# Scanning folded rows in quarters, and moving the edge checks to the end of the stage

**Trace summary.** How to read it: one execution, slowest core, us unless ns; L and a number is a source line. 1 busy time by engine, 2 the same in 40 slices (tenths; PEclk the granted TensorE clock), 3 DMA queues, 4 the chain that set the end, 5 groups by cost and what they waited for, 6 DMA issues and landing times. The chain is left out here.

```text
span 1964.0 us, 24838 instructions
## 1 busy us (share of the span) xinstructions
PE 1714.9 (87%) x6018; PEld 1046.5 (53%) x6018; DVE 1595.8 (81%) x4486; ACT 1249.6 (64%) x1712; POOL 1191.4 (61%) x1015
## 2 busy tenths in 40 slices
PE   6996899999999999999999999748877978663998
PEld 5883355555555555555555555434333535433777
DVE  4662799999999999999999999868999999525112
ACT  1336888888888888888888888317766666321000
POOL 1332778878887888888877778742254747500710
PEclk9998899999999999999999999869999999866899
DMA  4676888998898888888899888324332411130476
GB/s 117 197 242 227 318 332 340 347 346 344 341 345 333 336 340 340 342 338 344 341 345 349 344 345 342 103 76 147 119 128 77 150 52 60 61 109 1 136 197 182
DMA packets 137019, 468.08 MB, mean 238 GB/s; under 512 B 26168, under 2 KB 87647, under 8 KB 128374
## 3 DMA queue, kind: packets, MB, share of 16 engines
q1 hardware_dynamic: 89426, 361.93, 48.9%
q0 software_dynamic: 38256, 96.42, 15.2%
q10 hardware_dynamic: 9216, 8.39, 1.2%
HBM read 436.53 MB, written 52.04 MB: 249 GB/s over the span
## 5 line engine op out<-in xcount | busy, mean ns | idle before, releaser
L703 POOL DMA_INDIRECT near<-node_table,column x640 | 793.4, 1240 | 217.8 <-issue 198.4
L605 PE MATMUL p_f<-adj,fold_diag 128*128 128x512 f32 x1024 | 488.8, 612 | 20.3 <-DMA payload<-in_lane_up 15.6
L669 ACT ACTIVATE seen<-adj 128x8192 bf16<-128x8192 f32 x64 | 450.0, 7031 | 51.8 <-DMA adj<-in_adj 41.7
L674 ACT ACTIVATE seen<-adj 128x8192 bf16<-128x8192 f32 x64 | 448.9, 7015 | 0.1
L605 PEld LDWEIGHTS p_f<-adj,fold_diag 128*128 128x128 f32 x1024 | 186.8, 193 | 212.1 <-issue 178.5
L618 PE MATMUL p_o<-near,ident 128*128 128x256 f32 x1280 | 296.8, 388 | 0.0
L618 PEld LDWEIGHTS p_o<-near,ident 128*128 128x128 f32 x1280 | 242.4, 193 | 31.4
L605 PE MATMUL p_f<-half,fold_diag 128*128 128x512 f32 x512 | 234.4, 600 | 0.0
L1247 ACT ACTIVATE ex<-logit,top 128x64 f32<-128x64 f32 x536 | 178.6, 336 | 18.9 <-DVE top L1174 18.5
L538 DVE TENSOR_TENSOR near<-near,w 128x1280 f32<-128x1280 f32 x128 | 190.2, 1488 | 0.1
L1413 POOL TENSOR_TENSOR slice_sum<-slice_sum,sw 128x512 f32<-128x512 f32 x66 | 85.2, 1291 | 172.2 <-DVE sw L1184 171.9
(11 more groups left out here) (306 smaller groups left out, 2822.9 us busy)
## 6 DMA issues: line engine op xcount, KB each, us to landing
adj<-in_adj SPq DMA_DIRECT2D x64, 4096.0 KB
slice_weights_t<-sw_t SPq DMA_DIRECT2D x67, 256.0 KB, 2.0
big<-slice_weights_t SPq DMA_DIRECT2D x67, 256.0 KB, 3.0
near<-node_table,column POOLq DMA_INDIRECT x640
node_table<-row_out SPq DMA_DIRECT2D x64, 132.0 KB, 3.4
residual_rows<-x_sb SPq DMA_DIRECT2D x8, 1056.0 KB, 5.4
resid<-residual_rows SPq DMA_DIRECT2D x64, 132.0 KB, 2.9
x_sb<-in_x SPq DMA_DIRECT2D x8, 1024.0 KB, 7.8
```

The source lines that it names most:

```text
L605: mm = pe.matmul(p_f[u][:, at], fold_diag[:, g * P:(g + 1) * P], src, start=j == 0, stop=j == FOLDS - PAIRS - 1)
L669: nc.scalar.activation(seen[:], adj[:, u, :], ACT.Sign, accum_out=count[:, tile:tile + 1]).then_inc(counted, 1)
L674: nc.scalar.activation(seen[:], adj[:, u, :], ACT.Abs, accum_out=total[:, tile:tile + 1]).then_inc(counted, 1)
L703: pool.indirect_dma_start(out=near[:, n * SLOTS + k, :], out_offset=None, in_=node_table, in_offset=bass.IndirectOffsetOnAxis(ap=by, axis= ...
```

**Timings so far.**

| what | value |
|---|---|
| time, median of 3 (lowest, highest) | 1965.26 us (1962.48, 1967.92) |
| profiled execution: its own time, its span | 1965.93 us, 1964.0 us |
| busy over the span: PE, DVE, ACT, POOL | 87%, 81%, 64%, 61% |
| two MAX8 over 1024 codes (L721, L729), mean | 1224 and 1220 ns |
| gathers (L703) into dense slots, mean, and into the spare slot | 1240 ns and 1015 ns |
| ACT passes over a matrix tile (L669, L674), mean | 7031 and 7015 ns |

**Task.**

```python
h = (x @ W.T).reshape(n, H, D)
attn = s_src[:, None, :] + s_dst[None, :, :]
attn = attn + adj_matrix[:, :, None] * We[:, 0] + be
mask = (adj_matrix > 0)[:, :, None]
attn = jnp.where(mask, attn, -jnp.inf)
attn = jax.nn.leaky_relu(attn, ALPHA)
attn = jax.nn.softmax(attn, axis=1)
h_out = jnp.einsum('ijh,jhd->ihd', attn, h).reshape(n, H * D)
return h_out + x @ Wr.T + br
```

**Change tried.** The row maximum is taken over four quarters of 256 codes, 8 from each, into 32 leaders; the 16 codes come from the leaders, and both index searches run over the folded row. The replaced copy of the row is gone. Codes and values of all tiles are kept, and the sums over them that the checks need are formed once, after iteration 64 of the loop. Values are no longer multiplied by the test for a nonzero code before they are scored.

```diff
@@ -36,8 +36,8 @@
 NEARS = 3
 RESIDS = 6
 TAB = C + H
-SCAN = 5
-DECODE = 6
+SCAN = 6
+DECODE = 4
 PACK = 9
 PRE = 3
 SOFT = 11
...
@@ -52,6 +52,8 @@
 TOLERANCE = 1.5e-5
 TINY = 2.0 ** -100
 FW = 1024
+QUARTERS = 4
+QW = FW // QUARTERS
 EPS = 1e-5
 BIG = 2.0 ** 100
 
...
@@ -510,16 +512,13 @@
             lane1, lane = sb("lane1", [P, P], c=c2), sb("lane", [P, 1], c=c2)
             spare_no = sb("spare_no", [P, SPARE], c=c2)
             fold_diag = sb("fold_diag", [P, FOLDS * P], c=c2)
-            rest = sb("rest", [P, FW], c=c2)
-            code = sb("code", [P, 2, K], c=c2)
+            leaders = sb("leaders", [P, 2, 8 * QUARTERS], c=c2)
+            code = sb("code", [P, NT, K], c=c2)
+            value = sb("value", [P, NT, K], U32, c=c2)
             place = sb("place", [P, 2, K], U32, c=c2)
             group = sb("group", [P, K], U32, c=c2)
             shift = sb("shift", [P, K], c=c2)
-            value = sb("value", [P, K], U32, c=c2)
-            twin = sb("twin", [P, K], c=c2)
-            edge = sb("edge", [P, K], c=c2)
             gone = sb("gone", [P, K], c=c2)
-            absent = sb("neg_big", [P, K], c=c2)
             column = sb("column", [P, 2, K], U32, c=c2)
             by_edge = sb("by_edge", [P, K, H], c=c2)
             score = sb("score", [P, 3, K, H], c=c2)
...
@@ -594,7 +593,7 @@
                                 at = slice(side * 512, (side + 1) * 512)
                                 if n == 0:
                                     pe.wait_ge(adj_in[u], (tile // 2 + 1) * 16)
-                                    wait(pe, scanned, (tile - 2) * SCAN + 3)
+                                    wait(pe, scanned, (tile - 1) * SCAN)
                                 if j < FOLDS - 2 * PAIRS:
                                     g, src = j + PAIRS, adj[:, u, (j + PAIRS) * FW + side * 512:(j + PAIRS) * FW + (side + 1) * 512]
                                 else:
...
@@ -709,27 +708,29 @@
                     def _(dve):
                         v = nc.vector
                         dve.wait_ge(consts_in, 16 * len(consts))
-                        v.memset(absent[:], -BIG)
                         v.memset(spare_one[:], 1.0)
 
                         def scan_row(tile, n):
-                            u = tile % 2
-                            first, second = slice(0, 8), slice(8, 16)
+                            u, at = tile % 2, tile * SCAN
+                            first, second = code[:, tile, 0:8], code[:, tile, 8:16]
                             if n == 0:
                                 dve.wait_ge(folded, tile + 1)
-                                wait(dve, scored, tile * PRE)
-                                v.max(code[:, u, first], p_f[u][:]).then_inc(scanned, 1)
+                                for c in range(QUARTERS):
+                                    ins = v.max(leaders[:, 0, 8 * c:8 * c + 8], p_f[u][:, c * QW:(c + 1) * QW])
+                                ins.then_inc(scanned, 1)
                             elif n == 1:
-                                dve.wait_ge(scanned, tile * SCAN + 1)
-                                v.match_replace(rest[:], code[:, u, first], p_f[u][:], 0.0).then_inc(scanned, 1)
+                                dve.wait_ge(scanned, at + 1)
+                                v.max(first, leaders[:, 0, :]).then_inc(scanned, 1)
                             elif n == 2:
-                                v.max_index(place[:, u, first], code[:, u, first], p_f[u][:]).then_inc(scanned, 1)
+                                dve.wait_ge(scanned, at + 2)
+                                v.match_replace(leaders[:, 1, :], first, leaders[:, 0, :], 0.0).then_inc(scanned, 1)
+                                v.max_index(place[:, u, 0:8], first, p_f[u][:]).then_inc(scanned, 1)
                             elif n == 3:
-                                dve.wait_ge(scanned, tile * SCAN + 2)
-                                v.max(code[:, u, second], rest[:]).then_inc(scanned, 1)
+                                dve.wait_ge(scanned, at + 3)
+                                v.max(second, leaders[:, 1, :]).then_inc(scanned, 1)
                             elif n == 4:
-                                dve.wait_ge(scanned, tile * SCAN + 4)
-                                v.max_index(place[:, u, second], code[:, u, second], rest[:]).then_inc(scanned, 1)
+                                dve.wait_ge(scanned, at + 5)
+                                v.max_index(place[:, u, 8:16], second, p_f[u][:]).then_inc(scanned, 1)
 
                         def prefold(tile):
                             u = tile % 2
...
@@ -739,32 +740,37 @@
                                                    adj[:, u, (FOLDS - PAIRS) * FW:N], ALU.mult, ALU.max).then_inc(prefolded, 1)
 
                         def count_spares(tile):
-                            dve.wait_ge(scanned, tile * SCAN + 4)
-                            v.scalar_tensor_tensor(spare_seen[:], code[:, tile % 2, DENSE:K], 0.0, spare_one[:], ALU.is_gt, ALU.mult,
+                            dve.wait_ge(scanned, tile * SCAN + 5)
+                            v.scalar_tensor_tensor(spare_seen[:], code[:, tile, DENSE:K], 0.0, spare_one[:], ALU.is_gt, ALU.mult,
                                                    accum_out=spares[:, tile:tile + 1]).then_inc(spares_counted, 1)
 
                         def decode(tile, n):
-                            u, at, T = tile % 2, tile * DECODE, slice(tile, tile + 1)
-                            bits = code[:, u, :].bitcast(U32)
+                            u, at = tile % 2, tile * DECODE
+                            bits = code[:, tile, :].bitcast(U32)
                             if n == 0:
                                 dve.wait_ge(scanned, (tile + 1) * SCAN)
                                 v.tensor_scalar(group[:], bits, 27, None, ALU.logical_shift_right).then_inc(decoded, 1)
-                                v.tensor_scalar(value[:], bits, WINDOW_BITS, WINDOW_ONE, ALU.bitwise_and, ALU.bitwise_or).then_inc(decoded, 1)
+                                v.tensor_scalar(value[:, tile, :], bits, WINDOW_BITS, WINDOW_ONE, ALU.bitwise_and, ALU.bitwise_or).then_inc(decoded, 1)
                             elif n == 1:
                                 dve.wait_ge(decoded, at + 1)
                                 v.tensor_scalar(shift[:], group[:], 14.0, -float(FW), ALU.min, ALU.mult).then_inc(decoded, 1)
-                                v.scalar_tensor_tensor(gone[:], code[:, u, :], 0.0, absent[:], ALU.is_equal, ALU.mult,
-                                                       accum_out=missing[:, T]).then_inc(decoded, 1)
+                                v.tensor_scalar(gone[:], code[:, tile, :], 0.0, -BIG, ALU.is_equal, ALU.mult).then_inc(decoded, 1)
                             elif n == 2:
                                 dve.wait_ge(decoded, at + 3)
                                 v.scalar_tensor_tensor(column[:, u, 0:DENSE], shift[:, 0:DENSE], 14.0 * FW, place[:, u, 0:DENSE],
                                                        ALU.add, ALU.add).then_inc(columns_done, 1)
-                            elif n == 3:
-                                dve.wait_ge(decoded, at + 2)
-                                v.scalar_tensor_tensor(edge[:], code[:, u, :], 0.0, value[:].bitcast(F32), ALU.is_gt, ALU.mult,
-                                                       accum_out=found[:, T]).then_inc(decoded, 1)
-                                v.scalar_tensor_tensor(twin[:, 0:K - 1], code[:, u, 0:K - 1], TINY, code[:, u, 1:K], ALU.max, ALU.is_equal,
-                                                       accum_out=twins[:, T]).then_inc(decoded, 1)
+
+                        def compare():
+                            scratch = half[:, 0, 0:NT * K].rearrange("p (t k) -> p t k", k=K)
+                            step = Steps(dve, compared)
+                            dve.wait_ge(decoded, NT * DECODE)
+                            dve.wait_ge(folded, NT)
+                            step(v.tensor_scalar(scratch, code[:], 0.0, None, ALU.is_gt))
+                            step(v.tensor_reduce(listed[:], scratch, AX.X, ALU.add))
+                            step(v.tensor_tensor(scratch, scratch, value[:].bitcast(F32), ALU.mult))
+                            step(v.tensor_reduce(found[:], scratch, AX.X, ALU.add))
+                            step(v.scalar_tensor_tensor(scratch[:, :, 0:K - 1], code[:, :, 0:K - 1], TINY, code[:, :, 1:K], ALU.max, ALU.is_equal))
+                            step(v.tensor_reduce(twins[:], scratch[:, :, 0:K - 1], AX.X, ALU.add))
 
                         def pack(tile, n):
                             u, at = tile % 2, tile * PACK
...
@@ -804,13 +810,12 @@
                         def score_edges(tile):
                             u, s, r = tile % 2, tile % 3, tile % RESIDS
                             dve.wait_ge(resid_in[r], (tile // RESIDS + 1) * 16)
```

(21 more changed lines are left out.)

**After the run.** The edit cost 6.0% of the run time.

| kernel | median (lowest to highest), us | ratio to before, 95% interval |
|---|---|---|
| before | 1966.01 (1962.48 to 1967.92) | |
| changed | 2080.01 (2078.09 to 2093.12) | 1.0595 (1.0565 to 1.0625) |

The account below looks back on a forecast made before the run. GpSimd's eleven gathers were taken to decide: 17.5 to 18.8 us a tile, and with 18.0, 1.3 x 58 = 75 us more. It predicted 2035 us, range 1945 to 2085; no full sum to 2035 is given.

Parts of the forecast that it names:

- this chain of steps: VectorE's edge-scan stage: checks leave, scaling starts earlier, gather is held, GpSimd needs 17.5 to 18.8 us a tile, VectorE waits.
- gap: Between prefold and first big scaling on VectorE: losing 0.18 us of checks starts the scaling at 724.42, not 724.60.
- held gather: GpSimd's gather after the prefold waits for the first scaling's end: about 2.3 us instead of 1.00.
- VectorE waiting for rows: Edge-scan stage: after some six tiles of slack, VectorE waits for gathered rows; 75 us more over 58 tiles.
- the gain that could be kept: Edge-scan stage: of 1.4 to 1.9 us less VectorE work a tile, at most about 20 us in all is won.
- TensorE's busy share: Edge-scan stage: TensorE, busy 97.9%, leaves only 0.35 us a tile of VectorE's saving to be won.
- The mis-sized term: GpSimd's eleven gathers a tile: 18.0 us taken, 1.3 us more for 58 tiles, 75 us in all.
- The slack: Edge-scan stage: some six tiles of slack hide GpSimd's longer time before VectorE waits for gathered rows.
- The checks at the end: End of the stage: the new checks, six operations of about 1 us, hide in GpSimd's lag.
- The rival named in the prediction: A new wait keeps the gap over 1.30 us; TensorE rules at about 16.4, 1950 us; faster by over 0.3%: 0.24.

**Why the prediction was right, and what it mis-sized.**

The prediction said 2035 us (1945 to 2085) and slower; the change made the kernel slower, 2080.01 us against 1966.01.

**The main cause** is the 0.18 us of edge and twin checks that left the stretch between the prefold and the first big scaling of VectorE. That stretch shrank from 1.31 to 1.12 us. GpSimd starts its next gather 1.18 us after the prefold has ended; it used to be under way when the scaling began, and now comes just after and is held until the scaling ends, 2.30 us in place of 1.00. Eleven gathers a tile then need 17.5 us or more, where an iteration of the loop took 16.8. Moving those checks ahead of the prefold in the old kernel, and nothing else, took it to 2049.2 us (ratio 1.0408, 1.0382 to 1.0435); putting idle operations of the same kind in their place in the changed kernel brought that from 2080.0 to 1986.5 us. The prediction had this chain of steps from the old trace, and each of them showed: gap (1.13 forecast, 1.12 measured), held gather (2.3 and 2.30 us), VectorE waiting for rows.

**The new scan has no part in the loss.** With it alone, and the checks kept in each tile, the kernel took 1946.16 us (ratio 0.9882, 0.9861 to 0.9902). The prediction put the gain that could be kept at no more than about 20 us; that run kept 24 us by the same measurement (1970.23 beside it). The reason given, that TensorE's busy share leaves only 0.35 us an iteration, is not shown. That kernel won 0.33 us (16.44 us against 16.77), but 16.44 is also what eleven gathers need with a gap of 1.31 us (16.4, estimated from the traces' durations), and with one gather left out the changed kernel ran iterations of 16.0 to 16.2 us wherever VectorE did not wait for rows. So the 16.35 us read from the busy share was no floor for TensorE; which of the two sets 16.44 stays open.

**The mis-sized term** is 1.3 us an iteration for 58 tiles, 75 us. (Added to the old time it gives about 2040 us; where the other 5 us of the 2035 went, the prediction does not say.) Measured were 1.97 us an iteration, 110 us from tile 6 to 62. The term counted only the time that GpSimd needs to start eleven gathers. It left out how long rows take to land once they are needed at once. In 12 of 57 tiles the last gather was issued together with the next 4 MB matrix load, and its rows came 8 to 10 us after the issue, not 2.5; VectorE stood 7.7 to 9.7 us each time. With matrix loads of 0.5 MB in place of 4 MB the stage, read apart from the rest, ran at 17.93 us an iteration in place of 18.74 and had no wait for rows over 3.4 us: 45 us of the 110 (other data then also set the number of spare edges, so the split is rough). The other 65 us are the term as the prediction meant it, and it had 75. Part of the 45 us is TensorE, which came out of an 8.99 us stall at a granted clock of 0.50 (1.2 GHz), 0.65 on average over the next 8 us, and took 7.10 us for products that take 4.55 otherwise.

**The slack** was said to last some six tiles; with landings of 8 us it was gone at tile 2, where VectorE already waited 7.68 us. A minor miss, of a few microseconds.

**The checks at the end** were expected to hide behind GpSimd. They ran from 1387.69 to 1394.59 us, six operations of 0.75 to 1.23 us, while the last gather was being issued (until 1391.8) and landing; VectorE went on at 1394.6, 2.8 us after that issue, against 2.2 and 2.5 in the two tiles before. So they cost about half a microsecond.

**The rival named in the prediction**, that a new wait in the stretch would keep the gap over 1.30 us, did not come about: no steady tile had a gap over 1.13 us.

**What to carry to other kernels.**

When GpSimd issues gathers without pause, the time between two VectorE operations that hold it is a resource: before removing or moving small operations there, look whether a gather passes in that gap, and by how much. Here two checks of 0.09 us each were worth 80 us by their place alone, and the cure is to keep the quarter scan and leave the checks where they are (1946 us). An engine at its limit that is in step with the others can show no wait at all: in the kernel before, GpSimd stood still only for the 0.30 us between two issues, and VectorE waited 0.2 us for its rows. So count its instructions per iteration and what one costs, held and not held, before making another engine faster.

**What the runs showed of the hardware.**

- Whether a gather is held was decided within 0.2 us. Started 0.13 us ahead of the scaling it took 1.00 us and did not delay the scaling (1.48 us); started 0.06 us after, it ended 0.87 us behind the scaling and took 2.30 us. The page "SBUF — State Buffer" of the Trainium skill, section "SBUF: two separate sides", has the first of the two hold the port for its whole instruction; here a gather that started first did not hold the scaling back.
- The rows of a 128-row gather whose issue ended within 1.2 us of the start of a 4 MB load's issue were there 8 to 10 us later; behind a 0.5 MB load 3.5 to 3.8 us; with no fresh load mostly 2.4 to 3.2 us.
- More idle work made a kernel faster: 1986.46 us with three idle operations a tile, 1954.44 us with seven.
- With three idle operations in place of the checks, an iteration that waited for no rows took 16.3 us, 0.2 us less than its gathers need by the estimate (16.5). That did not cost 0.2 us but 0.9: the mean was 17.24.
